# Another order of the pooled sums, maxima and plane convolutions in the gate stage of a fused vision block

**Trace summary.** The page is one execution under the profiler, slowest core; times in us unless marked ns, Lnnn a source line. Parts: engine busy times, 40 slices in busy tenths (PEclk is TensorE's granted clock), DMA queues, the critical chain, the costliest instruction groups (busy, mean ns, idle before and its releaser), DMA issues.

```text
span 1691.2 us, 24956 instructions
## 1 busy us (share of the span) xinstructions
PE 1557.5 (92%) x8954; PEld 1491.0 (88%) x8954; DVE 1179.9 (70%) x1729; ACT 490.6 (29%) x735; POOL 251.2 (15%) x171
## 2 busy tenths in 40 slices
PE   3766768999999999899699999999999999999996
PEld 3555557999999999899599999999999999999996
DVE  5899896877787786799789997454444555544453
ACT  2534523234333333455343343111111111001100
POOL 4432431122222221000231220100000000000000
PEclk9967869999999999899799999999999999999998
DMA  7545211000000000110000101211000015553227
GB/s 176 132 105 133 84 40 47 1 1 0 0 0 0 0 15 11 44 32 0 1 20 20 39 19 44 76 40 34 25 25 25 25 63 63 68 51 57 101 19 58
DMA packets 110790, 71.59 MB, mean 42 GB/s; under 512 B 74212, under 2 KB 102806, under 8 KB 110486
## 3 DMA queue, kind: packets, MB, share of 16 engines
q1 hardware_dynamic: 105943, 70.87, 19.1%
q10 hardware_dynamic: 4800, 0.09, 0.2%
HBM read 56.70 MB, written 16.19 MB: 43 GB/s over the span
## 4 chain that ended last, share of the span: by engine, by line
PE 78%; DVE 10%; issue 6%; ACT 2%; POOL 2%; DMA 1%; ACTq 0%; SPq 0%; DVEq 0%; POOLq 0%
PE bank L1644 43%; PE bank L1280 9%; PE bank L1292 9%; PE bank L1462 7%; PE bank L1735 4%; DVE S L344 1%; PE bank L276 1%; PE bank L830 1%; DVE SQ L336 1%; DVE HL L1354 1%; PE bank L1999 1%; PE bank L1680 1%; DVE amax L611 1%; DVE pool L1100 1%; DVE gate L1135 1%
## 5 line engine op out<-in xcount | busy, mean ns | idle before, releaser
L1644 PE MATMUL bank<-xhi,kwh 128*128 (+1 forms) x1024 | 349.9, 342 | 0.3 <-DVEq L2099 0.3
L1644 PE MATMUL bank<-xlo,kwh 128*128 (+1 forms) x1024 | 349.3, 341 | 0.0
L1644 PE MATMUL bank<-xhi,kwl 128*128 (+1 forms) x1024 | 349.0, 341 | 0.0
L2042 DVE TENSOR_TENSOR prod<-sgk,bank 128x392 f32<-128x392 f32 x128 | 71.9, 562 | 271.5 <-ACT sgk L2025 271.5
L2025 ACT ACTIVATE sgk<-bank 128x392 f32<-128x392 f32 x128 | 63.7, 498 | 530.7 <-PE bank L1999 274.5
L1644 PEld LDWEIGHTS bank<-xhi,kwh 128*128 128x128 f32 x1024 | 192.6, 188 | 0.7 <-issue 0.7
L1644 PEld LDWEIGHTS bank<-xlo,kwh 128*128 128x128 f32 x1024 | 192.4, 188 | 0.0
L1644 PEld LDWEIGHTS bank<-xhi,kwl 128*128 128x128 f32 x1024 | 192.2, 188 | 0.0
L1292 PE MATMUL bank<-HH,wq 128*128 128x392 f32 x512 | 183.5, 358 | 0.6 <-DVE HL L1354 0.6
L1292 PE MATMUL bank<-HL,wq 128*128 128x392 f32 x512 | 173.4, 339 | 0.0
L1280 PE MATMUL bank<-XH,wq 128*128 128x392 f32 x512 | 171.5, 343 | 1.6 <-DVE XH L1084 0.9
(11 more groups left out here) (218 smaller groups left out, 3097.4 us busy)
## 6 DMA issues: line engine op xcount, KB each, us to landing
cwraw<-in_L_conv_conv_w SPq DMA_DIRECT2D x16, 576.0 KB, 3.9
kraw<-in_L_ffn_w_gate SPq DMA_DIRECT2D x16, 512.0 KB, 3.7
kraw<-in_L_ffn_w_up SPq DMA_DIRECT2D x16, 512.0 KB, 4.9
y_d<-XC SPq DMA_DIRECT2D x8, 784.0 KB, 3.9
fin<-y_d SPq DMA_DIRECT2D x8, 784.0 KB, 9.6
out<-fin SPq DMA_DIRECT2D x32, 196.0 KB, 8.1
X<-in_x SPq DMA_DIRECT2D x12, 392.0 KB, 5.9
raw<-in_L_ffn_up_kernel SPq DMA_DIRECT2D x8, 512.0 KB, 5.4
```

What stands on the lines that cost most here:

```text
L1644: mm = nc.tensor.matmul(dst, w(t), v(t), start=t == 0 and k == 0, stop=t == n - 1 and k == 2)
L2042: nc.vector.tensor_tensor(prod[:, f, :], sgk[:, f, :], banks[2 + f][:, 0:TC], ALU.mult).then_inc(k_prod, 1)
```

**Timings so far.**

- time, median of 3 runs: 1692.74 us (1691.97 to 1696.95)
- time of the profiled execution: 1693.21 us
- its span: 1691.2 us
- TensorE busy: 1557.5 us, 92% of the span
- VectorE busy: 1179.9 us, 70%
- ScalarE busy: 490.6 us, 29%
- GpSimd busy: 251.2 us, 15%
- one quarter in the hardware loop, from one column reduction to the same one of the next quarter (184.88 to 248.17 us): 63.3 us
- first product of the feed-forward net starts: 277.98 us

**Reference program.**

```python
def _zpool(x, axis):
    return jnp.stack([jnp.mean(x, axis=axis), jnp.max(x, axis=axis)], axis=1)

def _gate(p2, conv_w, conv_b, bn_w, bn_b, bn_rm, bn_rv, i):
    y = lax.conv_general_dilated(p2, conv_w, window_strides=(1, 1), padding=[(3, 3), (3, 3)], ...)[:, 0] + conv_b[0]
    y = (y - bn_rm[i]) * lax.rsqrt(bn_rv[i] + BN_EPS) * bn_w[i] + bn_b[i]
    return jax.nn.sigmoid(jnp.maximum(y, 0.0))
g_hw = _gate(_zpool(x, 1), ..., 0)
g_ch = _gate(_zpool(x, 3), ..., 1)
g_cw = _gate(_zpool(x, 2), ..., 2)
gate = (g_hw[:, None, :, :] + g_ch[:, :, :, None] + g_cw[:, :, None, :]) * (1.0 / 3.0)
return x * gate
```

**Modification.** On TensorE, `plane_tiles(q, 0, 0)` moves ahead of the turning of the second half's channel maxima, and plane 1 takes its sums before its maxima, both ahead of the second image convolution; in the last quarter the pieces that were between the parts of `plane_tiles(q, 1, 0)` follow it in another order. On VectorE the column sums are taken ahead of `quant_scaled` and the channel maxima, and `keep_max(q, 1)` is done after the first step of the tree of row maxima, not behind the tree. On ScalarE the sigmoid of the image gate is taken for each half, right behind the relu of that half.

```diff
@@ -816,11 +816,10 @@
 
             kinds = (kind,) if 0 in taps else ()
             n = CT * QB
-            if kinds == (1,):
-                if plane == 0:
-                    pe.wait_ge(mean_kept, q + 1)
-                else:
-                    pe.wait_ge(stat_ready, q * 2 + 2)
+            if kinds and plane == 0 and kind == 1:
+                pe.wait_ge(mean_kept, q + 1)
+            if kinds and plane == 1 and kind == 0:
+                pe.wait_ge(stat_ready, q * 2 + 2)
             if kinds:
                 pe.wait_ge(pooled[kind][plane], q + 1)
             for t in sorted(range(KS), key=lambda t: t != PAD)[taps.start:taps.stop]:
@@ -828,7 +827,7 @@
                 lo, hi = max(0, -d), min(H, H - d)
                 src = view(pool, (kind * 2 + plane) * PN + (lo + d) * SLOTS * QB, [SLOTS * QB, hi - lo], [1, n])
                 nc.tensor.matmul(banks[2 - plane][:, lo * n:hi * n], band[:, kind * KS + t, PAD:PAD + P], src,
-                                 start=t == PAD and kind == 1, stop=False)
+                                 start=t == PAD and kind != plane, stop=False)
 
         def plane_halo(q, plane):
 
@@ -858,29 +857,26 @@
             totalled_means(q)
             turn_taps(q, 0)
             plane_tiles(q, 0, 1)
+            plane_tiles(q, 0, 0)
             turn_max(q, 1)
             turn_back(pe, q, 2)
             if not last:
                 turn_piece(pe, q + 1, 0)
-            plane_tiles(q, 0, 0)
             ln_mean(pe, n + 2)
             turn_taps(q, 1)
+            plane_tiles(q, 1, 0)
             plane_tiles(q, 1, 1)
             image_conv(q, 1)
             if last:
-                plane_tiles(q, 1, 0, range(0, 2))
+                turn_back(pe, q, 3)
+                turn_taps(q, 2)
                 pe.wait_ge(hw_relu, n + 2)
                 ln_var(pe, nb(0))
-                plane_tiles(q, 1, 0, range(2, 4))
+                plane_halo(q, 0)
                 ln_spread(pe, nb(0))
-                plane_tiles(q, 1, 0, range(4, KS))
-                turn_back(pe, q, 3)
-                turn_taps(q, 2)
-                plane_halo(q, 0)
                 plane_halo(q, 1)
                 turn_taps(q, 3)
             else:
-                plane_tiles(q, 1, 0)
                 turn_back(pe, q, 3)
                 turn_taps(q, 2)
                 pe.wait_ge(hw_relu, n + 2)
@@ -978,9 +974,10 @@
             nc.scalar.activation(GHW[:, j * TC:(j + 1) * TC], conv_bank(j)[:, 0:TC], ACT.Relu, bias=gbias[:, 0:1],
                                  scale=gscale[:, 0:1]).then_inc(hw_relu, 1)
 
-        def image_gate(q):
-            act.wait_ge(hw_relu, q * 2 + 2)
-            nc.scalar.activation(GHW[:], GHW[:], ACT.Sigmoid).then_inc(hw_gate, 1)
+        def image_gate(q, j):
+            half = GHW[:, j * TC:(j + 1) * TC]
+            act.wait_ge(hw_relu, q * 2 + (j + 1))
+            nc.scalar.activation(half, half, ACT.Sigmoid).then_inc(hw_gate, 1)
 
         act.sem_inc(plane_relu, 2)
         act.sem_inc(cw_kept, 1)
@@ -1008,25 +1005,26 @@
             keep_weights(act, q, 1)
             keep_turned(act, q, 3)
             image_relu(q, 0)
+            image_gate(q, 0)
             if not last:
                 keep_turned(act, q + 1, 0)
             keep_weights(act, q, 2)
             ln_square(act, n + 2)
             spread_inverse(act, q, 3)
             if last:
+                spread_scale(act, q, 3)
                 image_relu(q, 1)
-                spread_scale(act, q, 3)
+                image_gate(q, 1)
+                keep_weights(act, q, 3)
                 ln_std(act, nb(0), 0)
-                image_gate(q)
-                keep_weights(act, q, 3)
                 plane_act(q, 0)
                 plane_act(q, 1)
             else:
                 spread_inverse(act, q + 1, 0)
                 spread_scale(act, q, 3)
                 image_relu(q, 1)
+                image_gate(q, 1)
                 spread_scale(act, q + 1, 0)
-                image_gate(q)
                 keep_weights(act, q, 3)
                 plane_act(q, 0)
                 plane_act(q, 1)
@@ -1050,7 +1048,7 @@
         one = Steps(dve, "gate_step", q * 2)
 
         def first():
-            dve.wait_ge(hw_gate, q + 1)
+            dve.wait_ge(hw_gate, q * 2 + 2)
             dve.wait_ge(plane_gate, q * 2 + 1)
             dve.wait_ge(pooled[0][1], q + 1)
             for ct in range(CT):
@@ -1099,7 +1097,7 @@
             dst = view(pool, 2 * kind * PN, [1, CT * QB], [SLOTS * QB, H])
             nc.vector.tensor_reduce(dst, v, AX.X, op).then_inc(pooled[kind][0], 1)
 
-        def row_maxima(q):
+        def row_maxima(q, between):
 
             op, n = ALU.max, CT * QB
 
@@ -1112,6 +1110,7 @@
             one = Steps(dve, "row_step", q * 3)
             dve.wait_ge(cmax_ready, q * 2 + 2)
             one.did(nc.vector.tensor_tensor(partial(0, 3), rows(0, 3), rows(3, 3), op))
+            between()
             one.wait()
             one.did(nc.vector.tensor_tensor(partial(0, 1), partial(0, 1), partial(1, 1), op))
             one.wait()
@@ -1166,11 +1165,10 @@
             dve.wait_ge(normed, normed_by(q * 2 + 1))
             pool_columns(q, 1)
             keep_mean(q, 1)
+            pool_columns(q, 0)
             quant_scaled(dve, nc.vector, q, 2)
             channel_max(q, 1)
-            pool_columns(q, 0)
-            row_maxima(q)
-            keep_max(q, 1)
+            row_maxima(q, lambda: keep_max(q, 1))
             if last:
                 ln_centre(dve, nb(0), xchunk(0))
             else:
```

**Estimate beforehand.** VectorE, nearly always busy in the gate stage, was taken as the bound, with only its waits to shorten. 1 us lost over three looped quarters and 2.5 us gained in the last gave 1691.2 us, 8 times in 10 between 1686 and 1696.

**Effect.** New time over old: 1.0034, so close to no change.

The changed kernel took 1698.49 us (median of 20 runs, 1696.23 to 1699.84) against 1692.34 us of the kernel before in runs beside it (20 runs, 1689.2 to 1697.51): a ratio of 1.0034, 95% interval 1.0028 to 1.0041. By the ratio it is 5.8 us slower; the medians lie 6.15 us apart. The range ended at 1696 us and the likeliest case was a gain of 1.5 us.

What follows compares the result with a forecast made beforehand.

Steps and rivals of the forecast that it cites:

- A looped quarter loses 0.35 us: Gate stage: ScalarE's gain of about 0.35 us against 0.7 us lost makes each looped quarter longer, 1 us for three.
- a gain of 0.35 us on ScalarE: Ahead of the gate's first sum: halving the image gate's sigmoid and moving its table load earlier frees ScalarE, about 0.35 us.
- a loss of 0.7 us on the way of the edges: SyncE's chain of edges, halo loads and taps starts 0.7 us later, with the kept maximum inside the row tree.
- The strongest way to a slower kernel: TensorE idles before plane 1, runs plane tiles slowly, image convolution holds ScalarE and halo product: 2 us a quarter, 1699 us.
- The 1699 us: Kernel time if TensorE's plane tiles run slow in each quarter and nothing is won at the end.
- The chance of 0.09: Whole kernel: the chance given to its being slower by over 0.3%.
- The last quarter gains 2.5 us: Last quarter: early column sums remove VectorE's 3.09 us wait for the mean, and the last taps come earlier; 2.5 us gained.
- The last taps: Last quarter: they hold TensorE to 276.86 us and come earlier, as the third taps are turned before the halo product.

**Why the prediction was wrong.**

**Main cause.** The change lets TensorE end the plane products earlier, while what it needs next, the scan's taps from a DMA, comes later. It idles, its clock falls from 2.4 to 1.2 GHz, and the norm's variance and the halo product behind the idle time, which the whole gate waits for, run slow: 1.37 and 3.33 us, not 0.77 and 1.75 to 2.49 us. The two parts together cost 1.3 us a looped quarter: 0.7 us for the later taps, which stayed when the idle time was filled, and 0.6 us for the slow clock. In three of six looped quarters another 1.1 to 1.2 us of waiting came on top, because the turned channel maxima now stand behind 28 products and not 14. With nothing but useless products put into that idle time, the changed kernel was level with the kernel before (ratio 0.9998), where unfilled it was 1.0034 and 1.0038 times as slow; filled in the looped quarters alone it was 1.0016. Level does not mean that the clock was the whole loss: in the traces the filled kernel still loses 3.4 to 3.7 us in the looped quarters, and its shorter last quarter pays for them.

**"A looped quarter loses 0.35 us": the step that failed.** The prediction summed a gain of 0.35 us on ScalarE and a loss of 0.7 us on the way of the edges, and took TensorE's products behind the taps at the lengths that they had before. The lateness was sized right: the store of edges came 0.62 us later and the taps 0.52 us. The 0.35 us credited to ScalarE were worth nothing, since the plane's relu waits for TensorE's halo product: with the clock held by filling, the quarters that nothing else disturbed took 63.94, 63.99 and 63.51 us and not 63.3 us. ScalarE was freed as forecast, and idled 4.06 us ahead of the plane's relu. But the halo product no longer started warm. A looped quarter that nothing else disturbed took 64.4 to 64.6 us (three of six) and not 63.3 us: some 1.3 us lost, nearly four times the forecast. The other three took 65.7 to 66.2 us, with VectorE waiting 1.07 to 1.23 us for the turned channel maxima, a wait that the prediction does not have. Seen from the gate's first sum the loss is 2.0 us; 0.7 us come back: the sum starts when GpSimd's two additions for the next norm have ended, and takes 3.63 us; in the kernel before it ran beside the second of them and took 4.32 us.

**"The strongest way to a slower kernel": right in kind, wrong in place.** It had TensorE go slow ahead of plane 1, in the plane products. There they took 8.23 us for 28, full pace; the slow stretch was behind them, and in three of six quarters ahead of them, in the products of plane 0 (9.91, 11.18 and 10.03 us for 28). The 1699 us came near the 1698.49 us measured for a reason it did not give. The chance of 0.09 was too small, as the rows before could have said: the profile before already had a halo product of 2.49 us with the clock falling in it after a 0.90 us wait, and a change that starts the edges later and readies plane 1 earlier lengthens that wait.

**"The last quarter gains 2.5 us": the wait went as forecast, the gain was too large.** The 7.09 us product group did become quick and VectorE's wait of 3.09 us for the mean went away. The quarter gained 1.4 us (38.6 to 37.3 us). The same slow clock took part of the rest: the variance took 1.37 us and the spread of the norm 1.87 us there. With the idle time filled the quarter took 35.3 us, 3.3 us less than before. The early column sums alone do not make the gain: with them, and the kept maximum put back behind the tree, the centring started as early (17.0 us into the quarter, 20.1 us before), and the quarter still took 38.5 us. The kept maximum moved into the tree of the kernel before, with the sums late, gave 37.5 us. These are single traces. The last taps, which the prediction took for the bound, were passed by ScalarE's chain.

**The kept maximum.** Moved into the tree together with the rest of the change, it does both kinds of harm: it delays the edges by its own 0.67 us and it lets plane 1 start some 2 us earlier, so that TensorE runs dry. Put back behind the tree in the changed kernel, that alone brought the ratio to 1.0008; moved into the tree in the kernel before, it alone made it 1.0015, and there the trace shows the later edges and no loss from the clock: the quarter whose halo product took 3.10 us was its shortest, 63.64 us.

**What stays open.** At the net's first product the changed kernel is 4.4 us behind, at the end 6.2 us in the profiled pair. One slow image convolution (VectorE waits 1.74 us behind it) and one slow group of the net are in that, and both also happen to the kernel before. There the one slow convolution cost its quarter 0.6 us (63.81 us); the changed kernel's two quarters with one took 1.5 to 1.8 us more than its undisturbed ones. How often each kernel meets them was not counted, so how much of the 5.8 us they carry on average is open. No kernel was run with the turned channel maxima put back ahead of the second 14 products, so what that order costs by itself is read from traces and not shown by a time.

**What to carry to other kernels.**

When a change moves work off an engine's critical end, ask what the engine then waits for, and what runs first when that wait ends: on TensorE price the product behind a longer idle time at the half clock too, not only at the length that its row shows today. Before more work is put ahead of something that another engine needs, ask what happens when that work is slow: 28 products ahead of the turned maxima held VectorE up in three of six quarters, 14 in none of the six of the kernel before. A row whose length already varies (2.39, 1.75 and 2.49 us for one product) is the warning. And an input whose consumer is not the critical one should not be readied ahead of one whose consumer is: here plane 1 was readied some 2 us earlier at the price of 0.67 us of the edges' time.

**What the runs showed of the hardware.**

- Idle times of 1.52 and 1.82 us with 0.62 us of work between them were enough for the granted clock to go from 1.00 to 0.50. In another quarter 2.38 us in one piece left the variance behind it at 0.77 us, so the same idle time does not always cost. The Trainium skill, page "TensorE: Matmul & The Clock Gate", section "What's actually happening", says that the gate sets the clock by how busy the array has recently been; the fall behind the two idle times agrees.
- VectorE's operations with two inputs stretch while GpSimd adds, its reductions don't. The changed kernel's column sums ran beside GpSimd's row sums in 3.41 us, as alone. In the kernel before the product of codes and scales took 0.69 us alone and 2.15 us beside GpSimd's addition:

```profile
170.80 0.69 DVE L656 TENSOR_TENSOR codes<-halves,codes 128x1024 bf16<-128x1024 f16 x1 [0.21 <-ACT codes L635]
...
178.53 2.67 POOL L933 TENSOR_TENSOR gate<-XN 128x1344 f32<-128x1344 f32 x1
...
179.60 2.15 DVE L656 TENSOR_TENSOR codes<-halves,codes 128x1024 bf16<-128x1024 f16 x1
```

  GpSimd's addition ended at 181.20 us, and 0.55 us later the product was done. The Trainium skill, page "SBUF — State Buffer", section "SBUF: two separate sides", tells of a port pair that one of the two holds for a whole instruction when VectorE reads two inputs; this row agrees. The order of the sums therefore gained nothing on the way to the edges: with the reduction in the shadow, the maxima that followed met GpSimd's next additions, 2.11 us and not 1.27 us for the second of them.
- A table load of ScalarE took 1.28 us each time. Moved ahead of the image gate's first half it held nothing up in the third quarter's timeline; in the last quarter, where the norm's square root lies between the sigmoids, there is one more of them in the chain that ends last.
